# The six steps that fill an attention pipeline, written out engine by engine in a new order

## Chip, cores, metric

One core of a Trainium2 chip. The metric is device microseconds of one execution.

## What is computed

Inputs: x of [4, 512, 128], 16 heads of 64, 8 experts. The reference, cut:

```python
def attn(x, Q_w, Q_b, K_w, K_b, V_w, V_b, O_w, O_b):
    q = einsum('bpm,hmd->bphd', x, Q_w) + Q_b        # k, v in the same way
    logits = einsum('bqhd,bkhd->bhqk', q, k) / sqrt(64)
    logits = where(triu(ones((s, s)), k=1), -100000.0, logits)
    attn = einsum('bhqk,bkhd->bqhd', softmax(logits), v)
    return einsum('bqhd,hdm->bqm', attn, O_w) + O_b

def ffn(x, router_w, up_proj, down_proj):            # top 2 of 8 experts
    gate = top2_softmax(x @ router_w.T)              # scores scaled to sum 1
    h = einsum('nh,ehd->end', x, up_proj)
    hidden = silu(h[..., :D]) * h[..., D:]
    return einsum('ne,end,edh->nh', gate, hidden, down_proj)

x = x + attn(layernorm(x), ...)
x = x + ffn(layernorm(x), ...)
```

## The kernel before

Every matmul operand is a float32 number split into two float16 parts, high and low; a product is three matmuls (high x high, high x low, low x high), which the helper `three` issues. ScalarE writes the high part, VectorE (or GpSimd) subtracts it from the source to get the low part: `x_high` and `x_low` for the transposed, normalised x, `halves_high` and `halves_low` for Q (index 0) and K (index 1), `values_high` and `values_low` for V, `high` and `low` for the exponentials.

Attention runs in 32 steps. A step is one pair of heads and one of the four batches: number s = 4 x pair + batch. Each stage of the work lags by some steps: the values and the plain scores by 2 (`VAL`, `MAX`), the row maximum by 3 (`ROW`), transposed scores and exponentials by 4 (`EXP`), the product with V by 5 (`ATT`), storing by 6 (`STORE`). For one step the work is:

- TensorE: `project` (Q, then K), later `values`, `scores_n` (five groups of plain scores, for the row maxima only), `max_rows` (transposes the eight maxima), `scores_t` (five groups of transposed scores, with the maximum folded in as extra rows of the operand), `attend`.
- VectorE: `halves_low`, `maxima` (five groups), `values_low`, one of five casts (`high`).
- ScalarE: `halves_high`, `values_high`, the row of maxima (`mrow`), five exponentials (`expo`), four casts (`high`).
- SyncE's DMA queue: copies of the halves from `halves` into `stack`, which has four slots (one a step, in turn); and the row of maxima, from `mrow` into `stack`. A copy waits for both halves of its step and for the transposed scores of the step whose slot it takes; `scores_n` waits for the copies, `scores_t` for the row.
- GpSimd: `low`, the low parts of the exponentials.

All engines have their own instruction list; its order is that of the code, and semaphores join them. `pipeline` sends an engine through steps 0 to 5 written out, then through six rounds of a loop over four steps, then through the last eight steps. In steps 0 to 5 only what is live runs: n0 to n5 name them from here on. The seventh step's first instruction on TensorE is the first group of `scores_n(n4)`, line 1153.

Ahead of and between these first steps other work is done, in `prepare` and in conditions on the step's number: x is loaded by batch, its statistics taken on VectorE (`statistics`), the root on ScalarE and the inverse on VectorE; batches 0 and 1 are scaled on VectorE (line 738), 2 and 3 on ScalarE (line 512); TensorE transposes a batch in four 128x128 pieces (line 1050). Q, K and V arrive as 512 KB each; `weights_high` and `weights_low` split the first pair of heads, `weights_high_rest`, a scaled copy, and GpSimd (line 435) the other seven. VectorE copies the biases of a pair into `bias` (line 893), which `halves_high` waits for. Two patterns (`stair`, `hot`) are copied into all four slots of `stack` by four DMAs of 256 KB (line 385). The later weights (O, up, down: four loads of 512 KB) are sent from SyncE in steps 1 to 4. Thirteen matmuls on constants come ahead of everything on TensorE (line 1055).

## Time and profile before

| | |
|---|---|
| median of 3 runs | 389.1 us (387.0 to 390.27) |
| the profiled execution | 389.23 us |
| its span, first to last instruction | 387.4 us |
| mean granted TensorE clock | 0.981 |
| TensorE, VectorE, ScalarE, GpSimd busy | 93%, 86%, 80%, 64% of the span |

The span is what the rows cover; what the execution's own time has beyond it lies around the first and the last instruction. Busy shares are means over the whole span, which holds the fill (steps 0 to 5), the steps in the loop, and the experts after them.

### The profile page before, as it was taken

Reading aid. Unit: us, or ns where it says so; the run is one execution under the profiler, and the core shown is the slowest. Engines: PE = TensorE matmul, PEld = TensorE weight load, DVE = VectorE, ACT = ScalarE, POOL = GpSimd, SP = SyncE. Lnnn points to the kernel's source line nnn. Section 1 sums busy time; section 2 is a strip of 40 time slices with the busy share of each in tenths; the row PEclk is TensorE's granted clock in tenths of the full one; section 3 lists DMA queues with packets and bytes.
Section 4 is the critical chain, followed back from the end, with each engine's and each line's share of the span. In section 5 each row is a group of like instructions: output and inputs, shape, how many; then the busy total and the mean of one; then the engine's idle time right before and its main releaser. Section 6 shows DMA issues by size and latency. Waiting matters only on the chain. (4 is left out here: it accounts for less than half of the span.)

```text
span 387.4 us, 14465 instructions
## 1 busy us (share of the span) xinstructions
PE 359.9 (93%) x4926; PEld 269.6 (70%) x4926; DVE 333.0 (86%) x1241; ACT 310.2 (80%) x622; POOL 247.2 (64%) x222
## 2 busy tenths in 40 slices
PE   5466899999999999999999999999889999999994
PEld 2132477777778777777777877788779985566663
DVE  5857789999999999999999999999998669678567
ACT  2556899888899889988889988998993638878882
POOL 5005477677677766767767777677483227779893
PEclk9967899999999999999999999999999999999999
DMA  8997455434553345533454334553300000000010
GB/s 194 216 238 178 117 110 119 91 84 95 118 109 85 81 96 118 112 81 81 101 119 106 81 81 102 119 109 83 117 3 3 2 3 0 3 28 8 22 30 28
DMA packets 43634, 33.64 MB, mean 87 GB/s; under 512 B 10160, under 2 KB 43088, under 8 KB 43600
## 3 DMA queue, kind: packets, MB, share of 16 engines
q1 hardware_dynamic: 43600, 33.19, 39.2%
q8 instruction: 20, 0.33, 0.3%
q14 instruction: 14, 0.11, 0.1%
HBM read 5.85 MB, written 1.05 MB: 18 GB/s over the span
## 5 line engine op out<-in xcount | busy, mean ns | idle before, releaser
L444 POOL TENSOR_TENSOR arena<-arena 128x512 f16<-128x512 f32 x152 | 179.4, 1189 | 77.7 <-ACT arena L578 67.5
L1043 PE MATMUL bank<-arena 128*128 128x128 f16 (+3 forms) x528 | 118.8, 260 | 9.2 <-DVE arena L857 5.3
L841 DVE CUSTOM_DVE_ANT_0 arena<-bank,arena 128x128 bf16<-128x128 f32 (+3 forms) x256 | 117.4, 487 | 4.5 <-issue 4.2
L1044 PE MATMUL bank<-arena 128*128 128x128 f16 (+3 forms) x528 | 119.6, 259 | 0.0
L1045 PE MATMUL bank<-arena 128*128 128x128 f16 (+3 forms) x528 | 118.0, 259 | 0.0
L571 ACT ACTIVATE arena<-bank 128x512 f32<-128x512 f32 x160 | 95.3, 596 | 16.9 <-PE bank L1140 16.0
L578 ACT ACTIVATE arena<-arena 128x512 f16<-128x512 f32 x128 | 81.4, 636 | 0.0
L1136 PE MATMUL bank<-arena 128*128 128x128 f16 (+3 forms) x256 | 76.4, 301 | 0.6 <-ACT arena L571 0.6
L1043 PEld LDWEIGHTS bank<-arena 128*128 128x128 f16 x528 | 51.7, 98 | 24.3 <-DVE arena L857 7.7
L1153 PE MATMUL bank<-arena 128*128 128x128 f16 (+3 forms) x256 | 61.8, 304 | 6.1 <-DVE arena L841 3.9
L1167 PE MATMUL bank<-arena 128*128 128x65 f16 x640 | 64.5, 195 | 1.1 <-issue 1.1
L1168 PE MATMUL bank<-arena 128*128 128x64 f16 x640 | 64.6, 193 | 0.0
L1169 PE MATMUL bank<-arena 128*128 128x65 f16 x640 | 64.3, 193 | 0.0
L1045 PEld LDWEIGHTS bank<-arena 128*128 128x128 f16 x528 | 51.7, 98 | 15.9 <-issue 1.3
L1167 PEld LDWEIGHTS bank<-arena 128*128 128x128 f16 x640 | 58.7, 97 | 1.6 <-issue 1.3
L1168 PEld LDWEIGHTS bank<-arena 128*128 128x128 f16 x640 | 58.6, 98 | 0.3
L1044 PEld LDWEIGHTS bank<-arena 128*128 128x128 f16 x528 | 51.7, 98 | 10.3 <-issue 0.5
L1169 PEld LDWEIGHTS bank<-arena 128*128 128x128 f16 x640 | 58.8, 97 | 0.0
L639 ACT ACTIVATE arena<-bank,arena 128x512 f16<-128x512 f32 x64 | 44.0, 687 | 15.3 <-PE bank L1045 8.7
L1137 PE MATMUL bank<-arena 128*128 128x128 f16 x256 | 56.1, 219 | 0.0
L1140 PE MATMUL bank<-arena 65*128 65x384 f16 (+1 forms) x192 | 53.1, 276 | 0.0
L857 DVE SCALAR_TENSOR_TENSOR arena<-bank,arena 128x512 f16<-128x512 f32 x64 | 47.8, 746 | 5.1 <-ACT arena L639 5.0
(105 smaller groups left out, 655.9 us busy)
## 6 DMA issues: line engine op xcount, KB each, us to landing
arena<-arena SPq DMA_DIRECT2D x64, 192.0 KB, 2.8
arena<-arena SPq DMA_DIRECT2D x64, 128.0 KB, 2.4
arena<-arena SPq DMA_DIRECT2D x64, 64.0 KB, 2.4
arena<-in_L_attn_x_dram SPq DMA_DIRECT2D x4, 256.0 KB, 3.9
arena<-arena SPq DMA_DIRECT2D x4, 256.0 KB, 6.6
arena<-in_L_ffn_up_proj_dram SPq DMA_DIRECT2D x2, 512.0 KB, 4.5
out_dram<-arena SPq DMA_DIRECT2D x8, 128.0 KB, 1.9
arena<-in_L_attn_Q_w_dram SPq DMA_DIRECT2D x1, 512.0 KB, 5.2
```

The lines of the kernel that those rows point to most:

```text
L444: g.tensor_tensor(Pl[:, n[1] % 2, u, :], P32[:, (5 * n[1] + u) % 4, :], Ph[:, n[1] % 2, u, :], ALU.subtract).then_inc(pl_done, 1)
L571: a.activation(P32[:, idx % 4, :], st_b[idx % 2][:, :], ACT.Exp, scale=1.0 / SC).then_inc(exp_done, 1)
L578: a.activation(Ph[:, m[1] % 2, u, :], P32[:, idx % 4, :], ACT.Identity).then_inc(pha_done, 1)
L841: v.tensor_tensor_reduce(junk[:, idx % 2, first:first + n], sn_b[idx % 2][:, first:first + n], mask[:, S - n:S], -1.0 / SC, 3e38, ALU.add, ...
L1043: pe.matmul(dst, ah, bh, start=first, stop=False)
L1044: pe.matmul(dst, ah, bl, start=False, stop=False)
L1045: return pe.matmul(dst, al, bh, start=False, stop=last)
L1136: pe.matmul(dst, st[:, KHI, keys], st[:, QHL, rows], start=True, stop=False)
L1153: mm = pe.matmul(sn_b[idx % 2][:, first:first + P * (i + 1)], st[:, QHL, P * i:P * i + P], st[:, KHI, 0:P * (i + 1)], start=True, stop=True)
L1167: pe.matmul(dst, ph, vh, start=(j == 0), stop=False)
L1168: pe.matmul(dst[:, 0:DH], ph, vl, start=False, stop=False)
L1169: mm = pe.matmul(dst, pl, vh, start=False, stop=(j == i))
```

## The change

It touches the six written-out steps and what lies between them; the loop and the steps after it keep their order.

- `pipeline` calls `first_steps(n0, ..., n5)` of each engine in place of `step` for steps 0 to 5. The lists hold the same projections, scores, exponentials and products as before, in an order of their own.
- Loads: the first pair of heads of Q and K is a DMA of its own (64 KB each) from ScalarE's queue, that of V one from SyncE's; the other seven pairs follow x, V's after the copies of n0 and the constants of slot 0.
- The constants go slot by slot, two DMAs of 128 KB each, between the copies; each slot has its semaphore.
- The copies of a step are four DMAs instead of six, with the same bytes (256 and 128 KB, twice); for it the places of Q's high and low part in `halves` are exchanged.
- O, up and down are loaded at steps 30 to 33.
- Batches 1, 2 and 3 are normalised on GpSimd: a power of -1/2, a subtraction and a multiplication with broadcast operands. Roots on ScalarE and inverses on VectorE remain for batch 0 only.
- The values of the first four steps go to four banks of PSUM that are not yet in use, instead of the bank that the Q projection shares.
- The third matmul of a projection alone waits for the low part of x, in the first four steps.
- The table of exponentials is asked for by an instruction on a dummy, after the halves of n0.
- Eight warm-up matmuls instead of thirteen.
- `max_row`, `max_rows`, `values_high`, `values_low`, `pair_bias`, `row`, `copies` are functions cut out of `step`, with the same body where the diff shows none.

The diff, cut:

```diff
-XT_BANK = [6, 7, 2, 3]
+XT_BANK = [6, 7, 6, 7]
...
+def v_bank(v):
+    return (st_b + o_b)[v[1]] if 0 <= number(v) < B else proj_b[0]
...
-def pipeline(eng, step, between=None):
-    for c in range(STORE):
...
-        step((0, c))
+FIRST = [(0, c) for c in range(STORE)]
+def pipeline(eng, first, step, between=None):
+    first(*FIRST)
...
-        sp.dma_start(wraw[i].rearrange("p a (h d) -> p (a h) d", h=2),
-                     (Q_w, K_w, V_w)[i].rearrange("h m d -> m h d")).then_inc(w_in[i], 16)
+        sp.dma_start(wraw[i][:, 1:PAIRS, :].rearrange("p a (h d) -> p (a h) d", h=2),
+                     (Q_w, K_w, V_w)[i][2:H].rearrange("h m d -> m h d")).then_inc(w_in[i], 16)
...
-    load_w(1)
+    sp.dma_start(wraw[2][:, 0, :].rearrange("p (h d) -> p h d", h=2),
+                 V_w[0:2].rearrange("h m d -> m h d")).then_inc(w0_in[2], 16)
     load_x(2)
     load_x(3)
-    load_w(2)
+    load_w(0)
+    load_w(1)
...
+    def copies(s):
+        r, p = s[1] % 4, s[1] % 2
+        if isinstance(s[0], int):
+            sp.wait_ge(lo_done, count(s, 2, 2))
+        wait(sp, st_mm, count(s, 5, -15))
+        for h in range(2):
+            own = slice(DH * h, DH * h + DH)
+            sp.dma_start(stack[0:DH, r, :, h, :], halves[own, p, :, :]).then_inc(dup_done[p], 16)
+            sp.dma_start(stack[DH:P, r, 1:3, h, :], halves[own, p, 1:4:2, :]).then_inc(dup_done[p], 16)
+    def constants(r):
+        for kind, pattern in ((KLO, stair), (QSH, hot)):
+            sp.dma_start(stack[DH:P, r, kind, :, :], pattern[DH:P].rearrange("p a b -> p (a b)").unsqueeze(1)
+                         .broadcast_to([DH, 2, S])).then_inc(rows_in[r], 16)
...
+    def first_steps(n0, n1, n2, n3, n4, n5):
+        copies(n0)
+        sp.wait_ge(const_done, 3)
+        constants(0)
+        load_w(2)
+        copies(n1)
+        constants(1)
+        row(n0)
+        copies(n2)
+        constants(2)
+        copies(n3)
+        row(n1)
+        constants(3)
+        row(n2)
+        copies(n4)
+        copies(n5)
...
-        if c == 1:
+        c0 = STEPS - 2
+        half = slice(E // 2 * (c - c0 - 1), E // 2 * (c - c0))
+        if c == c0:
             sp.dma_start(oraw.rearrange("p (a m) -> p a m", a=PAIRS),
                          O_w.rearrange("(a h) d m -> (h d) a m", h=2)).then_inc(w2_in[0], 16)
-        if c in (2, 3):
+        if c in (c0 + 1, c0 + 2):
...
-        if c == 4:
+                         up_proj[half].rearrange("e h n -> h e n")).then_inc(w2_in[c - c0], 16)
+        if c == c0 + 3:
...
-    sp.wait_ge(const_done, 3)
...
+    pool.wait_ge(half_done, 1)
+    def normalise(b):
+        tiles = slice(QT * b, QT * b + QT)
+        pool.wait_ge(stat_done, 9 * (b + 1))
+        g.tensor_tensor(rstd[:, tiles], rstd[:, tiles], minus_half, ALU.pow).then_inc(pow_done, 1)
+        pool.wait_ge(pow_done, b)
+        g.tensor_tensor(xn[:, tiles, :], xraw[:, tiles, :], mv[:, tiles, 0:1].broadcast_to([P, QT, P]),
+                        ALU.subtract).then_inc(mid_done, 1)
+        pool.wait_ge(mid_done, b)
+        g.tensor_tensor(xn[:, tiles, :], xn[:, tiles, :], rstd[:, tiles].unsqueeze(2).broadcast_to([P, QT, P]),
+                        ALU.mult).then_inc(xn_done, 1)
...
+    def first_steps(n0, n1, n2, n3, n4, n5):
+        normalise(1)
+        normalise(2)
+        normalise(3)
+        weights_low_rest(0)
+        weights_low_rest(1)
+        weights_low_rest(2)
+        for u in range(3):
+            low(n0, u)
+        low(n0, 3)
+        low(n0, 4)
+        for u in range(3):
+            low(n1, u)
...
+    for i in range(2):
+        act.dma_start(wraw[i][:, 0, :].rearrange("p (h d) -> p h d", h=2),
+                      (Q_w, K_w)[i][0:2].rearrange("h m d -> m h d")).then_inc(w0_in[i], 16)
...
-        act.wait_ge(w_in[i], 16)
+        act.wait_ge(w0_in[i], 16)
...
     root(0, stat_done, sd_done)
+    weights_high(0)
+    weights_high(1)
     x_high(0)
-    root(1, stat_done, sd_done)
-    weights_high(0)
...
-    weights_high(1)
+    def first_steps(n0, n1, n2, n3, n4, n5):
+        halves_high(n0, 0)
+        halves_high(n0, 1)
+        weights_high(2)
+        a.activation(dummy[:, 2:3], dummy[:, 2:3], ACT.Exp).then_inc(table_done, 1)
+        weights_high_rest(0)
+        values_high(n0)
+        x_high(1)
+        weights_scaled(0)
+        halves_high(n1, 0)
+        halves_high(n1, 1)
+        x_high(2)
+        weights_high_rest(1)
+        weights_scaled(1)
+        values_high(n1)
+        halves_high(n2, 0)
+        halves_high(n2, 1)
+        x_high(3)
+        weights_high_rest(2)
+        max_row(n0)
+        values_high(n2)
+        weights_scaled(2)
+        halves_high(n3, 0)
+        halves_high(n3, 1)
+        values_high(n3)
+        expo(n0, 0)
+        high(n0, 0)
+        expo(n0, 1)
...
     def prepare(c):
-        if c == 1:
-            root(2, stat_done, sd_done)
-        if c == 2:
-            x_high(2)
-            weights_high(2)
-            root(3, stat_done, sd_done)
-            normalise(3, xraw, xn, rs_done, ln_done)
-        if c == 3:
-            weights_high_rest(0)
-            weights_high_rest(1)
-        if c == 4:
-            weights_high_rest(2)
...
-            wait(act, dup_done[r], halfcount(s, 96, 0))
-        a.activation(halves[:, r, (2, 1)[i], :], proj_b[i][:, :], ACT.Identity,
+            wait(act, dup_done[r], halfcount(s, 64, 0))
+        a.activation(halves[:, r, (3, 1)[i], :], proj_b[i][:, :], ACT.Identity,
                      bias=bias[:, i:i + 1]).then_inc(hi_done, 1)
...
     normalise(0, xraw, xn, sd_done, rs_done, ln_done)
+    weights_low(0)
+    weights_low(1)
     dve.wait_ge(x_in[1], 16)
-    statistics(1, xraw, stat_done)
+    sums(1, xraw, stat_done)
     x_low(0)
-    weights_low(0)
-    normalise(1, xraw, xn, sd_done, rs_done, ln_done)
-    weights_low(1)
-    dve.wait_ge(cols_done, 3)
-    v.tensor_tensor(routl, cols[:, 3, :], routh, ALU.subtract).then_inc(cols_done, 1)
+    spread(1, stat_done)
...
+    def first_steps(n0, n1, n2, n3, n4, n5):
+        dve.wait_ge(cols_done, 3)
+        pair_bias(n0)
+        v.tensor_tensor(routl, cols[:, 3, :], routh, ALU.subtract).then_inc(cols_done, 1)
+        halves_low(n0, 0)
+        halves_low(n0, 1)
+        weights_low(2)
+        dve.wait_ge(x_in[2], 16)
+        statistics(2, xraw, stat_done)
+        values_low(n0)
+        x_low(1)
+        dve.wait_ge(x_in[3], 16)
+        statistics(3, xraw, stat_done)
+        halves_low(n1, 0)
+        halves_low(n1, 1)
+        maxima(n0, 0)
+        x_low(2)
+        maxima(n0, 1)
+        maxima(n0, 2)
+        halves_low(n2, 0)
+        maxima(n0, 3)
+        maxima(n0, 4)
+        halves_low(n2, 1)
+        values_low(n1)
+        x_low(3)
+        maxima(n1, 0)
+        values_low(n2)
+        maxima(n1, 1)
+        halves_low(n3, 0)
+        maxima(n1, 2)
+        halves_low(n3, 1)
+        maxima(n1, 3)
+        maxima(n1, 4)
+        pair_bias(n4)
+        maxima(n2, 0)
+        values_low(n3)
+        maxima(n2, 1)
+        halves_low(n4, 0)
+        maxima(n2, 2)
+        halves_low(n4, 1)
+        maxima(n2, 3)
+        high(n0, 3)
+        maxima(n2, 4)
...
+        dve.wait_ge(rows_in[3], 32)
...
     def halves_low(s, i):
-        hi, lo = ((2, 3), (1, 0))[i]
...
     def x_transposed(b):
-        pe.wait_ge(ln_done, QT * (b + 1))
+        pe.wait_ge(xn_done if b else ln_done, b if b else QT)
+        wait(pe, xl_done, b - 1)
...
     pe.wait_ge(const_done, 1)
-    for i in range(13):
+    for i in range(8):
...
+    def first_steps(n0, n1, n2, n3, n4, n5):
+        project(n0, 0)
+        project(n0, 1)
+        values(n0)
+        x_transposed(1)
+        project(n1, 0)
+        project(n1, 1)
+        values(n1)
+        x_transposed(2)
+        pe.wait_ge(cols_done, 2)
+        scores_n(n0, 0)
+        scores_n(n0, 1)
+        project(n2, 0)
+        scores_n(n0, 2)
+        project(n2, 1)
+        scores_n(n0, 3)
+        scores_n(n0, 4)
+        x_transposed(3)
+        values(n2)
+        max_rows(n0)
+        scores_n(n1, 0)
+        project(n3, 0)
+        scores_n(n1, 1)
+        project(n3, 1)
+        scores_n(n1, 2)
+        values(n3)
+        scores_t(n0, 0)
+        scores_n(n1, 3)
+        scores_n(n1, 4)
+        scores_t(n0, 1)
+        max_rows(n1)
+        scores_n(n2, 0)
+        pe.wait_ge(wrl_done, 2)
+        project(n4, 0)
+        scores_t(n0, 2)
+        scores_n(n2, 1)
+        project(n4, 1)
+        scores_t(n0, 3)
+        scores_n(n2, 2)
+        scores_n(n2, 3)
+        scores_t(n0, 4)
+        scores_n(n2, 4)
+        max_rows(n2)
+        scores_n(n3, 0)
+        project(n5, 0)
+        scores_t(n1, 0)
+        scores_n(n3, 1)
+        scores_t(n1, 1)
+        project(n5, 1)
+        scores_n(n3, 2)
+        scores_t(n1, 2)
+        scores_n(n3, 3)
+        scores_t(n1, 3)
+        attend(n0, 0)
+        scores_n(n3, 4)
+        attend(n0, 1)
+        scores_t(n1, 4)
...
-        if isinstance(s[0], int) and s[0] == 0:
-            pe.wait_ge(xl_done, b + 1)
-            pe.wait_ge(wl_done, i + 1)
...
+        if 0 <= number(s) < B:
+            pe.wait_ge(xh_done, b + 1)
+            pe.wait_ge(wl_done, i + 1)
+            pe.matmul(proj_b[i][:, :], wh[:, k, :], xTh[:, rows], start=True, stop=False)
+            pe.matmul(proj_b[i][:, :], wl[:, k, :], xTh[:, rows], start=False, stop=False)
+            pe.wait_ge(xl_done, b + 1)
+            pe.matmul(proj_b[i][:, :], wh[:, k, :], xTl[:, rows], start=False, stop=True).then_inc(proj_mm, 1)
+            return
...
-        wait(pe, vl_done, count(v, 1, 0))
+        if 0 <= number(v) < B:
+            pe.wait_ge(xl_done, b + 1)
+        else:
+            pe.wait_ge(lo_done, count(s, 2, 1) if live(s) else 2 * STEPS)
+            wait(pe, vl_done, count(v, 1, 0))
...
-            mm = three(proj_b[0][:, P * t:P * t + P], xTh[:, tok], xTl[:, tok], wvh[:, k, :], wvl[:, k, :])
+            mm = three(v_bank(v)[:, P * t:P * t + P], xTh[:, tok], xTl[:, tok], wvh[:, k, :], wvl[:, k, :])
...
-        if number(m) == 0 and u == 0:
-            pe.wait_ge(rows_in, 64)
+        if 0 <= number(m) < 4 and u == 0:
+            pe.wait_ge(rows_in[number(m)], 32)
         if u == 0:
             pe.wait_ge(shift_in[m[1] % 2], halfcount(m, 16, 16))
+        if number(m) == 0 and u < 2:
+            pe.wait_ge(vl_done, u + 1)
...
-            pe.wait_ge(dup_done[m[1] % 2], halfcount(m, 96, 96))
+            pe.wait_ge(dup_done[m[1] % 2], halfcount(m, 64, 64))
```

## Rows read from the trace of the kernel before

**Rows 1.** Windows of the fill and a later step: busy us, clock

```profile
10.00:23.00 13.00, 5.28 (x24) 2.08 (x25) 9.03 (x38) 7.48 (x19) 0.00 (x0) 0.91 1.10 208
10.10:11.00 0.90, 0.81 (x3) 0.22 (x3) 0.86 (x4) 0.04 (x1) 0.00 (x0) 1.00 1.25 272
...
54.50:62.50 8.00, 8.00 (x125) 6.32 (x123) 7.50 (x32) 7.21 (x14) 5.64 (x6) 1.00 0.47 102
```

**Rows 2.** TensorE in time: start, length, instruction, idle before

```profile
3.05 4.97 PE L1055 MATMUL bank<-arena 128*128 128x512 bf16 x13 [3.05 <-POOL arena L414]
...
22.91 0.61 PE L1153 MATMUL bank<-arena 128*128 128x512 f16 x1 [2.00 <-DMA arena<-arena]
...
46.34 0.38 PE L1153 MATMUL bank<-arena 128*128 128x512 f16 x1
47.20 0.27 PE L1181 MATMUL bank<-arena 128*8 128x128 f32 x1 [0.49 <-DVE arena L841]
...
54.52 0.38 PE L1153 MATMUL bank<-arena 128*128 128x512 f16 x1
```

**Rows 3.** Line 1181, whole span: min/median/max ns

```profile
L1181 PE MATMUL bank<-arena x32: 270/271/377, 30.8 to 278.1; 128*8 128x128 f32 x32
```

**Rows 4.** The page's slices: granted TensorE clock in tenths

```profile
PEclk9967899999999999999999999999999999999999
```

**Rows 5.** VectorE in order of time, 0 to 62 us

```profile
3.65 0.87 DVE L714 BATCH_NORM_STATS2 arena<-arena 128x6 f32<-128x128 f32 x4 [3.65 <-DMA arena<-in_L_attn_x_dram]
...
11.45 0.16 DVE L893 TENSOR_SCALAR arena<-arena 128x2 f32<-128x2 f32 x1
...
15.16 0.74 DVE L857 SCALAR_TENSOR_TENSOR arena<-bank,arena 128x512 f16<-128x512 f32 x1
...
38.43 1.08 DVE L893 TENSOR_SCALAR arena<-arena 128x2 f32<-128x2 f32 x1
```

**Rows 6.** The DMA queue of SyncE in order of time

```profile
8.48 5.98 SPq L385 DMA_DIRECT2D arena<-arena  x4
15.93 0.59 SPq L358 DMA_DIRECT2D arena<-arena  x1
...
19.52 0.60 SPq L360 DMA_DIRECT2D arena<-arena  x1
...
267.51 0.70 SPq L347 DMA_DIRECT2D arena<-arena  x1
```

**Rows 7.** The copy issued at 19.52: KB, us to landing

```profile
arena<-arena SPq DMA_DIRECT2D x1, 128.0 KB, 3.3
```

**Rows 8.** ScalarE in order of time, 0 to 62 us

```profile
11.70 0.69 ACT L639 ACTIVATE arena<-bank,arena 128x512 f16<-128x512 f32 x1 [1.56 <-DVE arena L893]
12.28 0.59 ACT L521 ACTIVATE arena<-bank 128x512 f16<-128x512 f32 x1
...
41.02 1.28 ACT L571 ACT_TABLE_LOAD   x1
```

**Rows 9.** VectorE by line, 3 to 22 us: busy, mean ns

```profile
L857 DVE SCALAR_TENSOR_TENSOR arena<-bank,arena 128x512 f16<-128x512 f32 x4 | 3.0, 748 | 1.1 <-ACT arena L639 1.1
L738 DVE TENSOR_SCALAR arena<-arena 128x128 f32<-128x128 f32 x8 | 2.4, 396 | 0.1
L743 DVE TENSOR_TENSOR arena<-bank,arena 128x512 f16<-128x512 f32 x3 | 2.1, 689 | 0.7 <-ACT arena L521 0.6
```

**Rows 10.** Two lines of GpSimd, whole span: min/median/max ns

```profile
L459 POOL TENSOR_TENSOR arena<-arena x4: 1006/1016/1028, 300.9 to 327.7; 128x4 f32<-128x4 f32 x4
...
L473 POOL TENSOR_TENSOR arena<-arena x13: 1265/1272/1278, 325.2 to 375.6; 128x512 f32<-128x512 f32 x13
```

**Rows 11.** GpSimd in order of time, 37 to 39.6 us

```profile
37.60 1.88 POOL L435 TENSOR_TENSOR arena<-arena 128x896 f16<-128x896 f32 x1 [3.99 <-ACT arena L506]
```

**Rows 12.** The page's groups: line 841 of VectorE

```profile
L841 DVE CUSTOM_DVE_ANT_0 arena<-bank,arena 128x128 bf16<-128x128 f32 (+3 forms) x256 | 117.4, 487 | 4.5 <-issue 4.2
```

**Rows 13.** TensorE at 270.7 us

```profile
270.70 0.38 PE L1136 MATMUL bank<-arena 128*128 128x512 f16 x1
```

180 lines of the change are left out of this document (88 added, 92 removed).

## Prediction, made before the change was run

> **What bounds the kernel now.** I read the page first, where TensorE is busy from the seventh of forty slices on, and then windows, which price the two regimes [rows 1]. From 10 to 23 us TensorE has 5.28 us of work in 13, with the DMA engines at a share of 1.10; from 54.5 to 62.5 it is busy for all 8.00. In the second regime the order of other engines cannot matter much. The transposed row maximum (line 1181) comes once a step: the one of step number 2 lies at 47.20 [rows 2], the last, number 31, at 278.1 [rows 3], so a step takes (278.1 - 47.2) / 29 = 7.96 us, all of it TensorE's. Whatever makes the seventh step begin earlier is therefore passed on to the end, microsecond for microsecond. So I ask only when that happens: before, at 54.52 us, with the first score matmul of n4 [rows 2]. The granted clock is below full (2.4 GHz) only ahead of that, in the first five slices [rows 4].
>
> TensorE's rows show three marks before it: the first score at 22.91, after 2.00 us of idle time ended by a DMA; n2's row maximum at 47.20, behind VectorE; then 7.32 us of unbroken work to 54.52 [rows 2]. The DMA that ends the first is found in SyncE's queue: the copies of n0 are issued from 15.93 on, right after VectorE's second half of n0 (15.16 + 0.74 = 15.90 [rows 5]); the last goes out at 19.52 [rows 6] and lands 3.3 us later [rows 7], at 22.8. These marks are what the change moves.
>
> **Head: halves of n0.** Before, bias and first half follow at 11.45 [rows 5] and 11.70 [rows 8]. VectorE loses the four scalings of batch 1 ahead of the bias (half of 2.4 us for eight [rows 9], 1.2 us) and some 0.1 us of small work. Eight instead of thirteen warm-up matmuls end near 3.05 + 8 x 0.382 = 6.1 instead of 8.02 [rows 2], so the transposes of batch 0 start when their data are there, about 0.4 us earlier. Against this I charge 0.3 us (0 to 0.5) for the two weight pieces that ScalarE issues beside x. Bias: 11.45 - 1.2 - 0.1 - 0.4 + 0.3 = 10.05. Then 4.2 us passed to 15.90, because x_high(1) (0.59 [rows 8]), x_low(1) (0.69 [rows 9]) and a whole set of statistics lay between the two halves. Now nothing does: one ScalarE half (0.69), one VectorE half (0.75), the second VectorE half behind it (0.75), about 2.2 us with handing over. The halves of n0 stand at 12.3, 3.6 us earlier.
>
> Here the Trainium skill speaks against the change: its page DMA: Bandwidth & Descriptors, "Issuing engines are not separate DMA queues", says that ScalarE's DMAs run on the same engines as SyncE's. No load issued by ScalarE is in this trace to show it. By that rule the sum of the head would be 0.2 us longer, since 128 KB more share the engines with x.
>
> **Copies of n0.** They no longer stand behind 1 MB of constants, whose four issues held SyncE for 5.98 us [rows 6], but four issues at 0.65 us from 12.4 on; the last, at 14.35, lands by the same 3.3 us at 17.6. Loads queued earlier (x, weight pieces, the rest of Q and K, 2.2 MB) are through by 12.6 even at 208 GB/s [rows 1].
>
> **Batch 1 on GpSimd.** Normalising moves to GpSimd: the power takes 1.02, a 128x512 float pass 1.27 [rows 10], so 1.02 + 2 x 1.27 + 0.1 = 3.66 us from about 9.95 to 13.65. No row has a broadcast operand on GpSimd; the 1.27 is the nearest row; no reason makes it cheaper, and the upper end, with the point where it hurts, is a rival below. Then transposes (0.6), the wait of x_high(1) behind weights on ScalarE (to 14.65), 0.59, x_low(1) 0.69: 16.0. Behind it stand one matmul, the second projection of n1, values(n1) and the transposes of batch 2 (0.4 + 0.65 + 0.65 + 0.6; a projection's three matmuls fill 0.81 to their end [rows 1]): 18.3. TensorE is mostly idle from 10 to 14, as it was ahead of the low-clock slices [rows 4], so part of this runs at 1.2 GHz; I add 0.6 (0 to 1.5). First score: 18.9, against 22.91.
>
> **A shared port.** At 38.43 the bias instruction took 1.08 us [rows 5], 0.16 at 11.45; it ended at 39.51, and GpSimd's 1.88 us pass of 37.60 ended at 39.48 [rows 11]. VectorE waited for GpSimd. In the new order weights_low(2) and the small additions of statistics 2 and 3 run beside GpSimd's normalising, three meetings. I charge 0.3 us, between 0 (they fall into gaps) and 1.27 (one full pass, on the path for weights_low(2)). The Trainium skill, SBUF — State Buffer, "SBUF: two separate sides", calls this an exclusive lock: the loser waits for the whole instruction. The trace agrees; by it alone the 1.27 would stand and the sum be 1 us longer.
>
> **From the first score to n2's row maximum** VectorE now has work without a break: three sets of maxima at 117.4 / 32 = 3.67 [rows 12], six halves at 0.748, three values and two x_low at 0.689 [rows 9], a cast of about 0.6 and the bias, 0.16: 11.0 + 4.5 + 3.4 + 0.8 = 19.7 us. From 18.9 + 0.4 this gives 39.0, and 39.1 for the maximum on TensorE, before 47.20. The bounds are 38.3 (neighbouring instructions overlap a little) and 41 (half of the 4.5 us that line 841 waits over the whole span [rows 12] comes back). Casts and weights of ScalarE, and GpSimd's low weights, lie beside this; if that cover goes, ScalarE's 2 x 0.95 us per weight is what shows. The load of the exponential table, 1.28 us at 41.02 [rows 8], moves to about 12, behind which only weights_high_rest(0), values_high(n0) and x_high(1) stand; that is in the 14.65.
>
> The DMA queue has to keep up. After the copies of n0 begin to move at 13.8 come constants(0), the rest of V and the copies of n1, 2.3 MB in all: at 208 GB/s landed by 24.8, while VectorE comes to n1 at about 26. The copies of n2 stand behind row(n0), which waits for a maximum at about 25: landed at 30.7, wanted at 32. Those of n3: 35.8, wanted at 39. Those of n4 stand behind the wait of row(n2): 39.5 + 0.7 + 4 x 0.65 + 3.3 = 46.1, wanted at about 47. So nothing is late, but n4 has under 1 us to spare, and it is what comes next.
>
> **Last block.** Before, 7.32 us with values(n3); without it (0.65) 6.7. ScalarE's five exponentials and their casts are now the tight partner: I add 0.9. 39.1 + 7.6 = 46.7; plus 0.5 for a second low-clock stretch (0 to 1.5) and 0.3 for the port: 47.5. The seventh step begins 54.5 - 47.5 = 7.0 us earlier (bounds 10.5 and 3).
>
> **Steps after it.** The copies of a step are four DMAs instead of six, with the same bytes; TensorE does not wait for them, so nothing. Waits added (GpSimd's constants of slot 3 at the end of VectorE's list, the value waits ahead of the first scores_t and attend) are met long before they are reached.
>
> **Later weights.** O, up and down (2 MB) leave the fill, but go in at steps 30 to 33, in SyncE's queue ahead of a row: a row issued at 267.51 [rows 6] is wanted by the score at 270.70 [rows 13]. With 512 KB ahead (2.5 us at 208 GB/s) it lands near 271.4. I charge 0.7 us over these steps, bounds 0 and 3.
>
> **Sum.** 7.0 - 0.7 = 6.3 us off the profiled execution's 389.2 (span 387.4 and 1.8 around it; the median is 389.1): 382.9, rounded 383.
>
> **Rivals.** *Paced by copies (386).* If the DMA engines move these copies slower than 208 GB/s, say 180, n1 lands at 26.6 and n2 at 32.5, and n4's margin is gone; each of the three then delays the chain by some 1 us, 3 in all. For: shares over 1 in the fill; against: the constants are as many and 2 MB less stand between.
> *Tail gives it back (387).* The three late loads each hold back a row by the full 2.5 us while TensorE has nothing else: 4 us net of slack lost. Against: 3 us between issue and need already hide most.
> *GpSimd too slow (398, slower).* A pass with a broadcast operand takes 4 us instead of 1.27. Then three normalisings take 9 us each, and batch 3, which TensorE wants at 21.8, stands at 9.95 + 27 = 37; its projection, its values, all of n3 and the low weights behind it on GpSimd follow, 15 us late, less the 6.3 gained. It is late from 1.5 us a pass, level with the kernel before at 2.5 and 1% slower at 3.2. Against: GpSimd's float passes are even, 1265 to 1278 ns [rows 10].
> *Tighter than summed (379.5).* Overlap on VectorE, no low clock, no waits in the last block: the seventh step at 44.0.
>
> **How the numbers follow.** Forecast 0.65, copies 0.12, tail 0.05, GpSimd 0.05, tighter 0.13. A difference of 1% (3.9 us) is about what these runs can tell from none. Faster takes the forecast and the tighter case, 0.77; within 1% the copies, the tail and a rest of the forecast's upper end, 0.18; slower 0.05. The range, 379 to 386.5, holds the forecast with its bounds (47.5 between 44 and 51), most of the tighter case and half of the copies'.
>
> **What would show it.** First score on TensorE near 18.9, n2's maximum near 39.1, n4's first score near 47.5; a table load near 12; GpSimd passes of 1.27 at 11 to 21; copies of n1 landed before 25; the step still 7.96. A first score behind a DMA, a step longer than 7.96, or passes over 2.3 us would make the prediction wrong.

## Result: 386.2 us, and the profile after

The changed kernel takes 386.2 us (median of 11 executions, 385.57 to 390.23), the kernel before, beside it, 388.76 (11). The ratio is 0.9954, with a 95% interval of 0.9932 to 0.9975: 2.6 us faster by the medians, 1.8 by the ratio, where 6.3 were forecast. Executions of one kernel lie up to 5.5 us apart (385.41 to 390.89 in one version below); the profiled one of the changed kernel took 386.89 (span 385.0).

TensorE of the changed kernel in order of time, with the marks that answer to [rows 2] and, last, to [rows 13] (start, length, instruction, idle time before it and its releaser; the line of n's scores is now 1369, of the maximum 1319):

```profile
20.85 0.60 PE L1369 MATMUL bank<-arena 128*128 128x512 f16 x3
...
27.09 0.27 PE L1319 MATMUL bank<-arena 128*8 128x128 f32 x1 [1.30 <-DVE arena L1001]
27.86 0.39 PE L1369 MATMUL bank<-arena 128*128 128x512 f16 x1 [0.50 <-DMA arena<-arena]
...
35.52 0.39 PE L1369 MATMUL bank<-arena 128*128 128x512 f16 x1 [0.79 <-DMA arena<-arena]
...
42.19 0.27 PE L1319 MATMUL bank<-arena 128*8 128x128 f32 x1 [2.27 <-DVE arena L1001]
...
49.69 0.39 PE L1369 MATMUL bank<-arena 128*128 128x512 f16 x1
...
267.80 0.39 PE L1352 MATMUL bank<-arena 128*128 128x512 f16 x1 [1.92 <-DMA arena<-arena]
```

The first score comes 2.06 us earlier than before (22.91), n2's maximum 5.01 earlier (47.20), the seventh step 4.83 earlier (54.52). Of these 4.83 the span keeps 2.4 (387.4 to 385.0): the last line is a stall near the end that the kernel before did not have. Much of the rest that the forecast had is missing in the head of the fill. These are VectorE, then ScalarE and GpSimd from 8.9 to 13.7, as in [rows 5], [rows 8] and [rows 10]:

```profile
10.03 0.17 DVE L928 TENSOR_SCALAR arena<-arena 128x2 f32<-128x2 f32 x1
...
12.18 0.75 DVE L1017 SCALAR_TENSOR_TENSOR arena<-bank,arena 128x512 f16<-128x512 f32 x1 [0.42 <-ACT arena L738]
12.85 0.84 DVE L847 SCALAR_TENSOR_TENSOR arena<-arena 128x128 f16<-128x128 f32 x1
```

```profile
12.36 1.28 ACT L596 ACT_TABLE_LOAD   x1
```

```profile
10.28 1.03 POOL L467 TENSOR_TENSOR arena<-arena 128x4 f32<-128x4 f32 x1 [3.68 <-DVE arena L825]
11.38 1.04 POOL L469 TENSOR_TENSOR arena<-arena 128x512 f32<-128x512 f32 x1
12.50 1.04 POOL L472 TENSOR_TENSOR arena<-arena 128x512 f32<-128x512 f32 x1
```

The bias stands at 10.03, the second half of n0 ends at 12.93, batch 1 is normalised at 13.54. TensorE takes it up late: its list has the values of n0 ahead of the transposes of batch 1, and they wait for VectorE's line 847:

```profile
13.83 0.26 PE L1189 MATMUL bank<-arena 128*128 128x128 f16 x1 [2.41 <-DVE arena L847]
...
15.07 1.06 PE L1197 MATMUL bank<-arena 128*128 128x128 f32 x4
```

Windows of the changed kernel (busy us of TensorE, weight loads, VectorE, ScalarE, GpSimd; then granted clock, DMA share, GB/s), as in [rows 1], with two windows of the tail:

```profile
10.00:14.00 4.00, 1.59 (x6) 0.43 (x5) 2.94 (x8) 3.20 (x6) 3.11 (x3) 0.50 0.25 40
14.00:18.00 4.00, 3.27 (x19) 2.11 (x18) 2.92 (x14) 2.73 (x4) 2.68 (x3) 0.50 0.87 186
18.00:22.00 4.00, 3.70 (x25) 2.25 (x23) 3.04 (x13) 2.33 (x4) 3.31 (x4) 0.74 0.89 191
...
266.00:270.00 4.00, 2.20 (x25) 1.87 (x26) 2.92 (x12) 1.80 (x6) 0.53 (x2) 0.91 0.89 252
270.00:274.00 4.00, 4.00 (x49) 3.04 (x47) 2.50 (x10) 3.59 (x7) 1.99 (x2) 0.66 0.48 137
```

From 10 to 18 the granted clock is 0.50 (1.2 of 2.4 GHz), and it is below full again from 266 to 274 (0.91, 0.66), behind the stall. SyncE's queue, as in [rows 6], shows the transfers behind the waits: the copies of n0, of n1, the row of n2 with the copies of n4 behind it, and the row at 263.10 that came out behind a load:

```profile
12.96 0.74 SPq L363 DMA_DIRECT2D arena<-arena  x1
...
23.29 0.76 SPq L364 DMA_DIRECT2D arena<-arena  x1
...
42.84 0.70 SPq L352 DMA_DIRECT2D arena<-arena  x1
43.63 0.61 SPq L363 DMA_DIRECT2D arena<-arena  x1
...
45.82 0.75 SPq L364 DMA_DIRECT2D arena<-arena  x1
...
261.78 1.27 SPq L404 DMA_DIRECT2D arena<-in_L_ffn_up_proj_dram  x1
263.10 0.70 SPq L352 DMA_DIRECT2D arena<-arena  x1
```

That load, issued at 261.78, took long to land (KB, us to landing; compare [rows 7]):

```profile
arena<-in_L_ffn_up_proj_dram SPq DMA_DIRECT2D x1, 512.0 KB, 5.7
```

So it landed near 267.5, and TensorE went on at 267.80.

### The profile page after: what moved, and what is told of

Read it like the earlier page. It is cut to its first block and busy times, and to the rows that moved or that the text cites. A ratio compares the mean times of both kernels' runs of the same rounds, so it can differ in the third digit from the quotient of the medians.

```text
span 385.0 us, 14385 instructions
## 1 busy us (share of the span) xinstructions
PE 357.8 (93%) x4921; PEld 269.6 (70%) x4921; DVE 331.4 (86%) x1232; ACT 307.3 (80%) x612; POOL 255.9 (66%) x231
## 5 line engine op out<-in xcount | busy, mean ns | idle before, releaser
L1189 PE MATMUL bank<-arena 128*128 128x128 f16 (+3 forms) x520 | 115.0, 256 | 6.1 <-DVE arena L847 2.4
L1190 PE MATMUL bank<-arena 128*128 128x128 f16 (+3 forms) x520 | 116.0, 256 | 0.0
L1191 PE MATMUL bank<-arena 128*128 128x128 f16 (+3 forms) x520 | 114.4, 256 | 0.0
L1352 PE MATMUL bank<-arena 128*128 128x128 f16 (+3 forms) x256 | 76.4, 301 | 2.6 <-DMA arena<-arena 1.9
L1189 PEld LDWEIGHTS bank<-arena 128*128 128x128 f16 (+1 forms) x520 | 50.9, 98 | 20.3 <-issue 4.1
L1369 PE MATMUL bank<-arena 128*128 128x128 f16 (+3 forms) x256 | 61.1, 302 | 2.1 <-DMA arena<-arena 1.3
L1191 PEld LDWEIGHTS bank<-arena 128*128 128x128 f16 (+1 forms) x520 | 50.9, 98 | 14.2
L1385 PEld LDWEIGHTS bank<-arena 128*128 128x128 f16 x640 | 58.7, 97 | 1.6 <-issue 1.3
L1386 PEld LDWEIGHTS bank<-arena 128*128 128x128 f16 x640 | 58.6, 98 | 0.3
L1387 PEld LDWEIGHTS bank<-arena 128*128 128x128 f16 x640 | 58.7, 97 | 0.0
L1190 PEld LDWEIGHTS bank<-arena 128*128 128x128 f16 (+1 forms) x520 | 50.9, 98 | 10.2 <-issue 0.3
```

The costliest lines, as they stand in the source:

```text
L1189: pe.matmul(dst, ah, bh, start=first, stop=False)
L1190: pe.matmul(dst, ah, bl, start=False, stop=False)
L1191: return pe.matmul(dst, al, bh, start=False, stop=last)
L1352: pe.matmul(dst, st[:, KHI, keys], st[:, QHL, rows], start=True, stop=False)
L1369: mm = pe.matmul(sn_b[idx % 2][:, first:first + P * (i + 1)], st[:, QHL, P * i:P * i + P], st[:, KHI, 0:P * (i + 1)], start=True, stop=True)
L1385: pe.matmul(dst, ph, vh, start=(j == 0), stop=False)
```

## Experiments: where the missing part went

Theories after the result: **tail** (a row behind a 512 KB load), **copies** (they land later than summed, or stand in the wrong place in SyncE's queue), **clock** (TensorE's idle waits in the fill bring the low clock). All times are medians; "before" is the kernel before on the same chip, 388.4 to 389.0 in all batches. Six or twelve executions each.

**Tail: the loads behind the row.** The later loads are sent after the row of their step.

```diff
                 if live(m):
                     row(m)
+                later(number(s))        # was ahead of row(m)
                 if live(s):
                     copies(s)
```

> The changed kernel with each later weight load sent behind the row of its step instead of ahead of it. Theory (queue): the row of n29 waited in SyncE's queue behind 512 KB, TensorE stood still 1.92 us for it and then lost some clock, which took back 2.4 of the 4.8 us gained at the fill. Then the lead over the kernel before stays near 4.8 us to the end: a span near 382.6 and no idle TensorE time ended by a DMA after 260 us. Rival (bytes): 2 MB more on the DMA engines slow the last steps wherever they stand in the queue; then the copies of these steps come late instead, and the span stays within 0.7 us of 385.0.

Measured 386.32 (384.4 to 389.85), ratio 0.9948 (0.9921 to 0.9974). In its trace the stall is gone; TensorE at the same place:

```profile
265.42 0.27 PE L1323 MATMUL bank<-arena 128*8 128x128 f32 x1
...
265.88 0.39 PE L1356 MATMUL bank<-arena 128*128 128x512 f16 x1 [0.19 <-DMA arena<-arena]
```

Its span was 382.6, in its quickest execution, 2.4 under the changed kernel's with a seventh step only 0.2 earlier (49.49). The mechanism is shown, 1.92 us of idle time becoming 0.19; the median could not be told from the changed kernel's. The traces of all versions together show what it costs. From the start of the seventh step to the end of the span it takes 332.9 to 333.5 us in the thirteen traces (the kernel before among them) whose loads are not ahead of a row at steps 30 to 33, and 334.5 to 335.4 in the seven where they are. So the place of the loads costs 1.0 to 2.4 us in a trace, 2.4 in the changed kernel's, and apart from it a lead at the seventh step reaches the end in full.

**The loads back in the fill**, in front of the copies of n1 to n3:

```diff
                 load_w(2)
+                later(0)
                 copies(n1)
...
                 row(n0)
+                later(1)
                 copies(n2)
                 constants(2)
+                later(2)
                 copies(n3)
...
                 constants(3)
+                later(3)
                 row(n2)
```

> The changed kernel with the four later weight loads back in the fill, between the copies, as in the kernel before. Theory (latency): the scores of n1 and n2 are paced by the way from the halves to the landed copies, some 6.7 to 7 us a step, with the DMA engines at shares of 0.7 to 0.9 there, so 2 MB more in that place delay them by 1 to 2 us each: the seventh step begins at 51 to 53 instead of 49.69, the tail has no stall, and the span is 385 to 387. Rival (slack): the fill is paced by VectorE and TensorE alone; then the seventh step still begins at 49.7 and the span falls to 382.6.

Measured 387.9, ratio 0.9995 (0.9967 to 1.0023). n1 then waits 1.33 us and n2 2.77 us for a DMA in the profile, and the seventh step begins at 55.84, later than the 51 to 53 expected; the clock is low there from 37 to 44 and from 47 to 51 too, so not all of this is the copies. The counterpart, moving only these loads in the **old** order, to steps 30 to 33 behind the rows:

> The kernel before with one part of the change alone: the four later weight loads (2 MB) taken out of steps 1 to 4 and sent at steps 30 to 33, behind the row of each step. Theory (the loads are a large part of the gain): the copies of n1 and n2 land sooner, as nothing of 512 KB stands ahead of them, and the seventh step begins 1.5 to 2.5 us earlier than 54.52; span 385 to 386. Rival (order): in the old order the scores of n1 and n2 wait for VectorE and ScalarE, not for copies, and the gain is under 0.7 us.

389.52, ratio 1.0022 (1.0004 to 1.004). Taking 2 MB out of the fill is worth nothing in the old order, where the fill waits for VectorE. In the new order the copies are late with the loads among them, by its profile; the two intervals just overlap.

**Six copies instead of four** for each tile (the 256 KB copy of four variants is sent as 192 and 64 KB, as before):

```diff
-sp.dma_start(stack[0:DH, r, :, h, :], halves[own, p, :, :])
+sp.dma_start(stack[0:DH, r, 0:3, h, :], halves[own, p, 0:3, :])
+sp.dma_start(stack[0:DH, r, QSH, h, :], halves[own, p, QSH, :])
```

> The changed kernel with six copies a step again (192, 64 and 128 KB, twice) instead of four. Theory (bytes): the same bytes move at the same rate, issue to last landing stays 6 to 7 us, and the marks stay within 0.5 us (span 384.5 to 385.5). Rival (small is quicker): in the kernel before six smaller copies had all landed 5.7 to 6.3 us after the first issue when the queue was free, against 6.6 to 7.0 here, so n1 and n2 begin their scores 0.5 to 1 us earlier and the span falls by as much. Second rival (issue): two more issues of 0.65 us hold SyncE longer, the row and the constants go out later, and the span is 0.5 to 1.3 us longer.

387.0, ratio 0.9971 (0.9947 to 0.9995). In the profile the waits of n1 and n2 for a DMA are gone and n3's scores begin at 40.49 instead of 42.30, but the seventh step begins at 49.35. Of these 1.81 us 1.02 were there at the first score already (19.83 against 20.85, as the clock fell at about 13.9 instead of 9.9); the rest can be the copies. With the loads behind the rows as well:

> The changed kernel with the later loads behind the rows (as in a_rows_first) and six copies a step (as in d_six_copies). Theory: in the profile of d_six_copies the scores of n1 and n2 no longer waited for copies, and the tail repair is worth up to 2.4 us, so the lead over the kernel before is 4.8 to 5.5 us at the seventh step and is kept to the end: span 382 to 382.6. Rival: what the copies give up is taken by VectorE and by low clock behind n3, as it was there, so the seventh step stays at 49.4 and the span is 382.3 to 382.8; and the times of single executions differ by more than that.

385.65, ratio 0.9935 (0.9915 to 0.9956), neither of the two told from the changed kernel; n3 at 41.03, seventh step at 49.57, behind 1.18 us of waiting for the copies of n4. In the changed kernel and these (49.49 with the loads behind the rows) it began between 49.3 and 49.7, whatever came earlier.

**Clock.** First thirteen warm-up matmuls as before, instead of eight:

> The changed kernel with thirteen warm-up matmuls again instead of eight. Theory (clock): TensorE was granted 1.2 GHz from 9.9 to 20.0 us, which made the projections and transposes of n0 and n1 some 2 us longer; with the longer warm-up the clock stays up, the first score comes near 19.3 instead of 20.85, and what follows moves with it by 1 to 1.5 us (span 383.5 to 384). Rival (copies): even then the copies of n1 land only some 6.7 us after its halves, behind the rest of V and the constants, and the seventh step gains under 0.5 us; or the warm-up does not hold the clock, and only the first transposes come 0.4 us later (span 385.0 to 385.4).

385.67, ratio 0.9921 (0.9889 to 0.9952). The low clock moved, to 14 to 22 (0.57, 0.58) and 34 to 38 (0.63); the first score came at 20.33, not at 19.3, and the seventh step at 50.30. Then idle matmuls, whose result nobody reads, in two gaps of the fill:

```diff
                 project(n0, 1)
+                filler(9)
                 values(n0)
                 x_transposed(1)
+                filler(4)
                 project(n1, 0)
```

> The changed kernel with thirteen idle matmuls on constants more in TensorE's list, nine behind the projections of n0 and four behind the transposes of batch 1, where TensorE stood still. Theory (clock): they keep TensorE at work from 10 to 16 us, the clock stays at 2.4 GHz there, the projections, values and transposes of n0 and n1 take half the time, and the first score comes near 19.3 instead of 20.85; the seventh step begins at 48.5 or so, span near 383.7. Rival (clock hidden): the first score comes earlier but the copies of n1 do not, since V and constants stand before them, and the seventh step stays within 0.5 us of 49.7. Second rival (they are in the way): they run at 1.2 GHz and push values and transposes back by up to 1.5 us.

385.33, ratio 0.9913 (0.9883 to 0.9943). First score at 19.09, clock 0.57 from 10 to 14, where the idle matmuls ran, and 1.00 from 14 to 26, then 0.64 from 26 to 30 and 0.73 from 42 to 46; seventh step 49.46, as the rival had it.

**The order of the queue**: copies of n4 ahead of the wait of row n2.

```diff
-                row(n2)
                 copies(n4)
+                row(n2)
```

> The changed kernel with SyncE's copies of n4 put ahead of its wait for row n2 (everything else as it is). So far the seventh step began at 49.35 to 49.7 in every variant of the changed kernel, though n3's first scores lay between 40.5 and 42.3. Theory: in the changed kernel the copies of n4 are ready at 40.1 (halves done) but stand behind the wait of row n2 (42.5) and are issued 43.6 to 46.6, the last landing at 49.5; put first they are issued at 40.2 to 43.2 and land by about 47, and row n2 goes out at about 43.5 instead of 42.84. Here TensorE's own work after n2's maximum (42.19) takes about 7.2 us, so the seventh step begins at 49.3 to 49.5, only 0.2 to 0.4 earlier, and the time is that of the changed kernel within 0.5. Rival: the step's cap is nothing but these copies, and it begins over 1 us earlier.

388.25 (385.23 to 390.59), ratio 0.9995 (0.9966 to 1.0023). In the profile the seventh step began at 48.76, 7.20 after n3's scores at 41.56. That is 0.93 earlier than in the changed kernel, where the theory had 0.2 to 0.4, but 0.57 of it stood at the first score (20.28) already. In time nothing was gained. That this median lies above the changed kernel's isn't settled, as the intervals overlap.

**The table load** back in front of the first exponential (the dummy Exp left out):

> The changed kernel without the dummy Exp that draws the exponential's table load to 12.4 us, so that it comes again in front of the first exponential (some 1.28 us there). Prediction's theory: in the new order that load lies on ScalarE behind n3's values, where ScalarE feeds n2's maximum and n4's halves: the later marks shift by 0 to 0.5 us, the median by at most 0.5. Rival: it still stands on the path as in the kernel before, and the seventh step begins 1.3 later.

387.76 (385.73 to 390.67), ratio 0.9981 (0.9955 to 1.0007). The load was at 31.55 and the seventh step at 49.31, no later than with it: hidden, by the trace. The median, 1.5 above the changed kernel's, missed the 0.5; the intervals overlap, so it isn't settled. The dummy Exp alone in the **old** order:

> The kernel before with one part of the change alone: the table of exponentials is asked for by a dummy instruction behind the last root, at about 19.6 us, instead of at the first exponential at 41.02. Theory (on the path): the 1.28 us at 41.02 stood between the transposed scores of n0 and everything on ScalarE behind them, and the seventh step begins 0.9 to 1.3 us earlier than 54.52; span 386.1 to 386.5. Rival (hidden): VectorE and TensorE set the pace there, and the gain is under 0.4 us.

388.53, ratio 1.0005 (0.9985 to 1.0026): nothing in time, though its seventh step began 1.53 earlier (its trace lacks a stretch of low clock that the kernel before has from 38 to 41).

**All four edits together**, with six copies and with four:

> The changed kernel with all four edits together: later loads behind the row of the step, six copies, idle multiplications in the two gaps of the fill, copies of n4 ahead of row n2. Theory (each edit takes away one named wait): first scores of n0 at 19, of n3 at 40.6, and with the cap of the copies of n4 gone the seventh step begins at 47.8 to 48.3; no stall at steps 30 to 32; span about 381 and a median of 383 to 384. Rival (the clock takes back what the waits give): a slice of 0.6 to 0.75 appears between 26 and 48, the seventh step stays at 49.3 or later, and the median is 385 or more.

> The same with four copies for each tile instead of six: it tells whether splitting the copies still counts once the other waits are gone. Theory: n1 and n2 begin 0.5 to 0.9 late each behind the four larger copies as in the changed kernel, so the seventh step begins 0.5 to 1 later than with six, and the median is 0.5 to 1 above it. Rival: the waits only move, and the two are the same within 0.3.

Six: 384.8, ratio 0.9905 (0.9878 to 0.9932). Four: 383.67, ratio 0.9879 (0.9852 to 0.9905). Both theories on the copies fell: four are no worse. By the traces the rival on the clock won, as the seventh steps began at 50.12 and 50.46; the medians lie under the 385 that it named. Why is in the version with four. Windows, then TensorE:

```profile
26.00:30.00 4.00, 2.58 (x10) 1.13 (x11) 4.00 (x15) 2.49 (x5) 2.15 (x2) 0.85 0.45 97
30.00:34.00 4.00, 3.63 (x29) 2.55 (x27) 3.14 (x16) 2.53 (x5) 0.41 (x1) 0.72 0.89 198
38.00:42.00 4.00, 1.55 (x15) 0.95 (x14) 3.44 (x16) 2.54 (x6) 2.73 (x4) 1.00 0.67 145
42.00:46.00 4.00, 4.00 (x20) 2.12 (x19) 2.19 (x9) 1.36 (x3) 1.09 (x1) 0.57 0.62 141
```

```profile
41.50 0.27 PE L1329 MATMUL bank<-arena 128*8 128x128 f32 x1 [2.27 <-DVE arena L1005]
41.61 0.38 PE L1379 MATMUL bank<-arena 128*128 128x512 f16 x1
...
45.19 0.63 PE L1194 MATMUL bank<-arena 128*128 128x512 f16 x1
...
50.46 0.38 PE L1379 MATMUL bank<-arena 128*128 128x512 f16 x1
```

From 38 to 42 TensorE had 1.55 us of work, idle 2.27 us at a stretch for VectorE's maximum of n2; from 42 to 46 it is busy throughout and VectorE (2.19) and ScalarE (1.36) are not: a matmul that lasted 0.38 now lasts 0.63. So the saved waits were paid back at half clock. The Trainium skill, TensorE: Matmul & The Clock Gate, "HAM oscillation — how this bites in real kernels", describes this: a wait long enough for the clock gate to close makes the next block start at half rate, every time it recurs. The rows here agree in part: the block behind the wait began at full rate (0.38 at 41.61) and was at half rate about 1 us later, and the same 2.27 us in the changed kernel (at 42.19 above) were followed by full clock.

**The waits filled**: idle matmuls into banks that nothing reads any more, where TensorE waits for the maxima.

```diff
+                pe.wait_ge(vl_done, 1)
+                filler(5, 2)
                 max_rows(n0)
+                filler(3, 2)
...
+                pe.wait_ge(vl_done, 3)
+                filler(5, 6)
                 max_rows(n1)
...
+                filler(10, 6)
                 max_rows(n2)
```

> The version with all edits and four copies for each tile, and idle multiplications also where TensorE waits for VectorE's maximum of n0 (5, and 3 behind it where the copies of n1 are awaited), of n1 (5) and of n2 (10); all write banks that nothing reads any more. Theory: the low clock of the stages 26 to 34 (0.85, 0.72) and 42 to 46 (0.57) there follows TensorE's idle waits of 1.14, 0.86 and 2.27 us; each matmul of 512 columns then took 0.43 us instead of 0.22. With the waits filled the granted clock stays at 1.00 from 10 to 50, the seventh step begins at 47.8 to 48.6 instead of 50.46, and the profiled span comes to 381 to 382, the median to 382 to 383. Rival: the chip takes the low clock at some other place whatever TensorE does, the seventh step stays at 49.4 or later and the median at 383.5 or more.

> The same idle multiplications in the version with six copies. Theory: as there, the seventh step moves from 50.12 to 47.5 to 48.3; six copies against four now differ by what the copies of n1 are late (n1 begins at 27.41 against 27.69), so the medians of the two lie within 0.5. Rival: splitting costs SyncE's queue in every step, and six are over 1 us slower.

Four copies: **382.49**, ratio 0.9847 (0.9822 to 0.9873). Six: 382.34, 0.985 (0.9823 to 0.9876); within 0.2. Windows and TensorE with four copies:

```profile
26.00:30.00 4.00, 2.92 (x25) 1.72 (x24) 3.31 (x12) 2.58 (x4) 1.88 (x1) 1.00 0.61 118
30.00:34.00 4.00, 3.15 (x25) 1.77 (x24) 3.28 (x16) 2.58 (x5) 1.16 (x1) 1.00 0.86 207
38.00:42.00 4.00, 3.88 (x23) 1.82 (x22) 2.85 (x15) 1.94 (x5) 3.40 (x3) 1.00 0.82 173
42.00:46.00 4.00, 3.63 (x56) 2.60 (x55) 3.41 (x14) 3.34 (x8) 1.04 (x1) 1.00 0.31 77
```

```profile
37.94 2.11 PE L1199 MATMUL bank<-arena 128*128 128x512 bf16 x9
40.17 0.27 PE L1335 MATMUL bank<-arena 128*8 128x128 f32 x1
...
47.48 0.38 PE L1385 MATMUL bank<-arena 128*128 128x512 f16 x1
```

In these windows the clock is full (it was 0.61 from 10 to 14), ScalarE and VectorE are fed from 42 to 46 (3.34, 3.41), and the seventh step begins at 47.48, 2.98 earlier than without these matmuls. Of that 0.86 came ahead of the first score (19.46 against 20.32), where the two versions have the same list, and 2.12 behind it. The medians differ by 1.2 us, with overlapping intervals.

**How the missing part divides.** The same version with the copies of n4 behind the row again, without idle matmuls at the maxima and with them:

> The version with all edits and four copies, but the copies of n4 again behind the wait of row n2: it undoes that one edit in its company. Theory: without it the seventh step waits for these copies, issued from 42.8 on, until 49.4 or later; since the low clock holds that version's seventh step at 50.46 anyway, the median is the same within 0.5. Rival: the median goes up by 1 or more.

> The version with later loads behind the row, all idle multiplications and four copies, but with the copies of n4 behind the wait of row n2 as in the change. Theory: with the clock full the order of this queue decides: row n2 is issued at 40.6, the copies of n4 from 41.4 to 44.4, the last landing at 47.9 to 48.3, so the seventh step begins 0.4 to 0.8 later than the 47.48 of the version with these copies first, and the median is 0.3 to 0.9 above its 382.49. Rival: the order is worth nothing even now, the two begin within 0.2 of each other.

385.25, ratio 0.991 (0.9884 to 0.9936), against 383.67; and 382.72, 0.9861 (0.9834 to 0.9888), against 382.49. With the clock full the order is worth nothing that can be told in time: row n2 went out at 40.32, the last copy of n4 at 43.91, and the seventh step began at 47.13, which is 28.40 us behind the first score against 28.02 with these copies first. The 1.6 us without them, for which the rival spoke, has overlapping intervals too. Last, the changed kernel with nothing but the idle matmuls:

> The changed kernel with nothing but the idle multiplications (9 and 4 in the first two gaps of the fill, 5 and 3, 5, and 10 at the waits for the maxima): SyncE's order is that of the change. Theory (clock first, copies of n4 and the tail beside it): the granted clock is 1.00 from 14 to 50; n2's maximum comes at about 40.5, its row goes out at 41.1 and the copies of n4 from 41.9 on, the last landing at about 48.3, so that the seventh step begins at 48.0 to 48.8 instead of 49.69; the stall of 1 to 2 us behind the up load at steps 30 to 32 stays; median 384 to 385. Rival: the clock had no part in what the changed kernel lost, the seventh step begins at 49.3 or later and the median is 386 within 0.5.

383.42 (381.98 to 385.03), ratio 0.986 (0.9831 to 0.989), clear of the changed kernel's interval: 2.8 us by the medians, 3.6 by the ratios, from the idle matmuls alone. Its profile is that of its slowest execution; the seventh step began there at 48.44, and TensorE still waited 0.47 and 0.94 us for DMAs at 265 to 267. The clock rows read 1.00 in all slices, but TensorE's own rows show that this holds from about 14 us on only. Ahead of that a projection's matmul took 0.63 us, as at 0.50 in the changed kernel, where it takes 0.38 at full clock:

```profile
10.00:14.00 4.00, 4.00 (x11) 1.47 (x10) 2.62 (x11) 2.47 (x4) 3.11 (x3) 1.00 0.30 47
```

```profile
10.68 0.63 PE L1321 MATMUL bank<-arena 128*128 128x512 f16 x1
```

So the mean clock of an execution leaves out a slow start, and it has to be read with care. Within two versions the executions with the higher mean are the quicker ones: 383.27 and 384.19 at 0.997 and 0.998 against 385.11 to 386.21 at 0.984 to 0.990 with idle matmuls in the first two gaps, and 382.71 to 383.29 at 0.999 to 1.00 against 384.05 to 385.30 at 0.986 to 0.991 with all four edits. In the changed kernel itself it is not so: three executions at 0.998 and 0.999 took 386.09 to 386.20, no less than those at 0.984 and 0.985 (385.57 to 390.23). Whether they started slowly is not shown. The 2.8 us are measured for the idle matmuls; that they come by way of the clock is what the traces show, not what every execution bears out.

**The same edit in the kernel before** (idle matmuls 6, 5, 5, 5, 6 and 8 ahead of its first projections and scores, 4 and 3 in each of the next two steps):

> The kernel before with idle multiplications in the waits of its own fill (6 ahead of the first projection, 5, 5, 5 and 6 ahead of the next ones, 8 ahead of n0's first scores, 4 and 3 in each of the next two steps) and nothing else. Its granted clock was 0.50 to 0.93 from 22 to 42. Theory (there TensorE waits for VectorE in every step of the fill, so a faster TensorE mostly waits longer): the seventh step begins 0 to 1.5 earlier than 54.52 and the median is 387.3 to 388.6; then the new order is worth some 4 to 5 at full clock, 383.42 against this. Rival (the clock costs the old order as much as the new one): the median falls by 2.5 or more, to 386 or less, and the new order is worth no more at full clock than the 2.5 measured.

388.87, ratio 0.9985 (0.9964 to 1.0006), at a clock of 1.00 in all slices, with which TensorE's own rows agree from 9.73 on:

```profile
PEclk9999999999999999999999999999999999999999
```

The seventh step is where the first theory had it, 0.78 earlier, and the time is 0.3 above its range. But the test is not clean: the six at the head put the transposes of batch 0 off from 7.86 to 9.73. TensorE there:

```profile
9.73 0.60 PE L1050 MATMUL bank<-arena 128*128 128x128 f32 x4
...
46.42 0.27 PE L1192 MATMUL bank<-arena 128*8 128x128 f32 x1 [0.49 <-DVE arena L841]
...
53.74 0.38 PE L1158 MATMUL bank<-arena 128*128 128x512 f16 x1
```

From there to the seventh step it took 44.01 us instead of 46.66, so the old order may carry a loss of its own of up to 2.65. What the reorder is worth with the clock out of the way stays open: 5.4 us by the two medians (388.87 and 383.42), 2.8 if those 2.65 could be had.

## Why the prediction missed, point by point

The direction was right; the size was not, 6.3 against 2.6. In the profiled execution, 2.4 against 6.3, the 3.9 us that are missing divide into 2.2 at the seventh step (49.69 where 47.5 was forecast) and 1.7 at the later weights (2.4 where 0.7 was charged). A lead at the seventh step was passed on to the end in full, as forecast.

*Head.* The bias was forecast for 10.05 and stood at 10.03, the halves of n0 for 12.3 and ended at 12.93. Not every term of that sum held: the eight warm-up matmuls ended at 6.62, not at 6.1, and the transposes of batch 0 began 0.24 earlier (7.62 against 7.86), not 0.4. GpSimd's passes with a broadcast operand took 1.04, less than the 1.27 of the nearest row; the rival of slow passes was out. The shared port took 0.56 (0.84 for line 847, where 0.28 is the least), inside the 0 to 1.27 charged at 0.3.

*Clock: the step that failed.* "TensorE is mostly idle from 10 to 14 ... I add 0.6 (0 to 1.5)", and 0.5 for a second stretch. The mechanism was seen, its size was not: the granted clock was 0.50 from about 9.9 to 20.1. In that time n0's values took 1.24 us, the transposes of batch 1 1.06, the projections of n1 2.51 and n1's values 1.03; in the changed kernel with idle matmuls, at full rate, they took 0.67, 0.61, 1.67 and 0.67. So an estimate from these rows is 2.2 us ahead of the first score, where 0.6 was charged and 1.5 was the bound. That is 1.6 of the 1.95 by which the first score was late (20.85 against 18.9); the transposes' place behind n0's values, which the sum left out, fits the rest. The second stretch did not come in the fill of this trace, but behind the stall at the end. Idle matmuls alone brought 2.8 us by the medians (383.42), against 1.1 for the two terms together. Why the clock fell at 9.9 is not shown: TensorE had stood idle for 0.99 us (to 7.62) and 0.52 (to 8.96), and its longest wait, 2.41, came after. The place moves: in other variants it was 14 to 22, 26 to 34 or 42 to 46.

*VectorE's chain and the copies.* From the first score to n2's maximum 20.2 were forecast and 21.34 measured; the copies of n1 and n2 cost 0.50 and 0.79 of that. They were summed as bytes at 208 GB/s, landing at 24.8; but they are issued from 21.11 to 24.05 only, when their halves are done, and the last, sent at 23.29, landed 4.5 us later, at 27.8. The last block took 7.50, under the 8.4 forecast. In all 47.5 became 49.69. n4's margin was indeed the next thing, yet moving these copies changed no time that could be told. The rival paced by copies named 386, and 386.2 was measured, but that is luck: its three waits of some 1 us were 0.50, 0.79 and none in the trace, and with six copies the waits of n1 and n2 went without a gain in time.

*Later weights: the second term that was too small.* 0.7 charged, bounds 0 and 3: in the profiled execution they cost 2.4 (4.83 less the 2.4 that the span kept), in the seven traces with this order 1.0 to 2.4. The medians did not resolve it. The load lands in 5.7 us, not in the 2.5 of 512 KB at full rate, and the half clock behind the 1.92 us stall adds its part.

*Shared port.* The Trainium skill, SBUF — State Buffer, "SBUF: two separate sides", has the loser wait for a whole instruction. Line 847 began 0.35 us into GpSimd's 1.04 us pass and ended 0.15 after it: the trace agrees, at 0.56 and not at the full pass, since it met the pass midway.

*Table load.* It went to 12.36 as forecast; by the trace it is hidden there.

The division: 2.8 us for the idle matmuls is measured; the loads behind the rows and the copies of n4 first together bring 0.9 more (383.42 to 382.49, intervals overlapping). With all three the kernel takes 382.49, 1.5% under the kernel before, with its seventh step at 47.48, where the forecast had 47.5. That the two meet is in part luck: this version has another order of the copies than the forecast, its n2 maximum came 1.07 late (40.17 against 39.1), and its last block took 7.31 where 8.4 was forecast.

## What to carry to other kernels

When a reorder takes waits out of a fill, ask what clock TensorE will have when its work next sets the pace: here a wait of 1 to 2 us was often, not always, followed by a stretch at half clock. Idle matmuls into banks that nothing reads any more, about as long as the wait, gave back more than any further change of order. Copies are priced from their issue, not from bytes alone. A small transfer that someone awaits goes ahead of a large one in the same queue.

## What the runs showed of the hardware

- TensorE idle 2.27 us (39.9 to 42.2) in the changed kernel was followed by a clock of 1.00, the same wait in the version with all four edits by 0.57; the cause of the difference is open.
- A granted clock that reads 1.00 did not mean full rate at the start of the span: in the changed kernel with idle matmuls the window of 10 to 14 reads 1.00, while a 128x512 matmul there took 0.63 us, as at 0.50, where it takes 0.38 at full clock. The durations of the matmuls tell the rate.
- GpSimd takes 1.04 us for a 128x512 float pass with a broadcast operand, against 1.27 for the plain one [rows 10].
- The power on GpSimd, 128x4, costs 1.03 us, as much as a pass of 128 times the columns.
